# Reordering the first and last batches of a fused token mixer, attention and feed-forward kernel

**Profile.** How to read it: one execution, slowest core, us unless ns; L and a number is a source line. 1 busy time by engine, 2 the same in 40 slices (tenths; PEclk the granted TensorE clock), 3 DMA queues, 4 the chain that set the end, 5 groups by cost and what they waited for, 6 DMA issues and landing times. The chain is left out here.

```text
span 497.0 us, 11727 instructions
## 1 busy us (share of the span) xinstructions
PE 446.2 (90%) x3648; PEld 357.4 (72%) x3648; DVE 400.9 (81%) x1712; ACT 374.9 (75%) x773; POOL 118.3 (24%) x164
## 2 busy tenths in 40 slices
PE   5777799999999999999999999999986946994997
PEld 4655678888888888889888888887765623221996
DVE  2678666898989899898989989899875645999674
ACT  1225856668999999999999999998663645996980
POOL 7013110322423314041240413223131115500000
PEclk9889979999999999999999999999897976998899
DMA  8808546334657556483754828467491002220244
GB/s 243 292 0 101 71 68 103 55 82 62 106 70 90 69 70 99 52 118 51 86 85 56 109 50 109 60 80 90 58 113 12 9 1 42 44 42 0 84 126 124
DMA packets 51442, 39.55 MB, mean 80 GB/s; under 512 B 16787, under 2 KB 50870, under 8 KB 51382
## 3 DMA queue, kind: packets, MB, share of 16 engines
q1 hardware_dynamic: 50406, 37.76, 47.2%
q10 hardware_dynamic: 976, 1.05, 0.7%
HBM read 6.65 MB, written 4.10 MB: 22 GB/s over the span
## 5 line engine op out<-in xcount | busy, mean ns | idle before, releaser
L639 ACT ACTIVATE probs<-ps_t 125x375 f32<-125x375 f32 x250 | 118.0, 481 | 32.8 <-PE ps_t L1435 28.9
L1066 DVE CUSTOM_DVE_ANT_0 masked<-ps_s,causal 125x250 bf16<-125x250 f32 x256 | 91.4, 415 | 0.0
L1062 DVE CUSTOM_DVE_ANT_0 masked<-ps_s,causal 125x125 bf16<-125x125 f32 x256 | 58.5, 285 | 25.5 <-PE ps_s L1411 25.4
L1430 PE MATMUL ps_t<-q_stack,k_stack 98*125 98x250 bf16 x250 | 68.5, 283 | 4.9 <-ACT probs L639 2.3
L503 POOL TENSOR_TENSOR rstd<-var_eps,minus_half 125x2 f32<-125x2 f32 x48 | 33.6, 699 | 154.9 <-DVE var_eps L1046 58.8
L532 POOL TENSOR_TENSOR parts<-rest,parts 128x500 bf16<-128x500 f32 x32 | 35.9, 1122 | 127.6 <-ACT parts L670 127.6
L1348 PE MATMUL bank_a<-w_sb,hid_t 128*125 128x256 f32 x256 | 64.0, 395 | 1.1 <-ACT hid_t L621 1.1
L646 ACT ACTIVATE ps_t<-diagonal 125x375 f32<-125x375 bf16 x110 | 53.5, 487 | 3.1
L1348 PEld LDWEIGHTS bank_a<-w_sb,hid_t 128*125 128x125 f32 x256 | 48.1, 196 | 8.2 <-ACT hid_t L621 1.4
L1432 PE MATMUL ps_t<-q_stack,k_stack 98*125 98x125 bf16 x250 | 53.5, 219 | 0.0
L1410 PE MATMUL ps_s<-k_stack,q_stack 96*125 96x125 bf16 x256 | 47.3, 223 | 6.5 <-DVE score_max L1066 3.3
(11 more groups left out here) (163 smaller groups left out, 979.3 us busy)
## 6 DMA issues: line engine op xcount, KB each, us to landing
q_stack<-parts SPq DMA_DIRECT2D x96, 128.0 KB, 4.2
k_stack<-parts SPq DMA_DIRECT2D x96, 128.0 KB, 4.9
out<-h SPq DMA_DIRECT2D x16, 224.0 KB
n_rows<-f_w_t SPq DMA_DIRECT2D x2, 1024.0 KB, 9.3
h<-x SPq DMA_DIRECT2D x2, 750.0 KB, 10.4
n_rows<-w_t ACTq DMA_DIRECT2D x1, 512.0 KB, 3.4
w_sb<-w_t SPq DMA_DIRECT2D x1, 512.0 KB
max_t<-neg_max SPq DMA_TRANSPOSE x32, 2.3
```

Source lines behind the costliest of these rows:

```text
L639: act.activation(probs[(b.n * GROUPS + g) % 3][:, :, j, :], head_bank(b, h)[0:TT, 0:3 * TT], ACT.Exp, scale=HEAD_DIM ** -0.5).then_inc(s_e ...
L1062: dve.tensor_tensor_reduce(masked[:, j, 0:TT], ps_s[0:TT, 0, j * TT:(j + 1) * TT], causal[:, TT:SEQ], 1.0, LOWEST, ALU.add, ALU.max, score ...
L1066: dve.tensor_tensor_reduce(masked[:, j, TT:], ps_s[0:TT, 1 + j // 2, j % 2 * SEQ:(j % 2 + 1) * SEQ], causal[:, :], 1.0, LOWEST, ALU.add, A ...
L1430: pe.matmul(head_bank(b, h)[0:TT, TT:3 * TT], k[:, 0, :], q, start=not masked_there, stop=False, skip_group_check=True)
```

**Old kernel.**

| | before |
|---|---|
| time, median of 3 runs | 499.71 us (497.38 to 500.18) |
| profiled execution | 498.81 us, span 497.0 us |
| PE busy | 446.2 us (90%) |
| VectorE (DVE) busy | 400.9 us (81%) |
| ScalarE (ACT) busy | 374.9 us (75%) |
| GpSimd (POOL) busy | 118.3 us (24%) |

**Computes.**

```python
# token part
emb   = x.T @ w_emb.T + b_emb                      # 250 x 256
h     = relu(emb @ w1.T + b1)                      # 250 x 512
gates = softmax(h @ w2.T + b2)
y     = emb + emb * gates
h     = layernorm(y) * gamma + beta
# attention on layernorm(h), 16 heads, latent width 128, causal
q_lat = einsum('bqhd,hdl->bhql', q, k_eff);  c_kv = n @ W_dkv.T
h     = h + softmax(causal(q_lat @ c_kv.T / 4)) @ c_kv, taken through v_eff
# feed-forward on layernorm(h): 8-bit quantised, one scale for the whole tensor
h     = h + qlinear(gelu(qlinear(layernorm(h), f_w1, f_b1)), f_w2, f_b2)
```

**Change tried.** No instruction is added or taken away and no tile is resized; the calls in `fill` and `drain` stand in another order on the sync engine, GpSimd, ScalarE, VectorE and TensorE. The steady `step`s are as they were. Some of it: TensorE does the first batch's `logit` ahead of `merged_weights` and `hidden(b[1], 0)` ahead of both; VectorE takes `gate_max(b[0])` ahead of the evictions of the merged weights; ScalarE's four large roundings of the feed-forward weights (`rounded_weights`, `integer_weights`), which stood around batch 1's parts, are spread, with three of them set later, behind the exponentials of batch 0. In the exit, batch 15's latent rows, keys and score products stand earlier among batch 13's and 14's shifted scores, and several `norm2`, `norm2_range` and `residual_moments` change places with attention work.

```diff
@@ -448,11 +448,11 @@
 
             def drain():
                 turned_maxima(b[14], 0)
+                stacked(b[15], 0, 2, s_part3)
                 stacked(b[15], 1, 0, s_part1)
+                stacked(b[15], 1, 2, s_part3)
                 max_rows(b[14], 0)
                 stacked(b[15], 1, 1, s_part2)
-                stacked(b[15], 0, 2, s_part3)
-                stacked(b[15], 1, 2, s_part3)
                 turned_maxima(b[14], 1)
                 max_rows(b[14], 1)
                 turned_maxima(b[15], 0)
...
@@ -724,61 +724,59 @@
                 value_rows(b[0])
                 norm1(b[1])
                 norm_t(b[1])
+                gate(b[2])
+                first_part(b[1], 0)
+                latent(b[1])
                 rounded_weights(0)
-                first_part(b[1], 0)
-                gate(b[2])
                 second_part(b[1], 0)
-                integer_weights(0)
-                latent(b[1])
-                rounded_weights(1)
                 first_part(b[1], 1)
+                second_part(b[1], 1)
+                hidden(b[3], 0)
                 hidden(b[3], 1)
-                integer_weights(1)
-                hidden(b[3], 0)
-                second_part(b[1], 1)
                 value_rows(b[1])
                 norm1(b[2])
-                exponentials(b[0], 0, 4)
+                gate(b[3])
+                exponentials(b[0], 0, 2)
                 norm_t(b[2])
-                exponentials(b[0], 4, 1)
-                gate(b[3])
+                exponentials(b[0], 2, 4)
                 first_part(b[2], 0)
-                exponentials(b[0], 5, 1)
                 latent(b[2])
-                exponentials(b[0], 6, 2)
+                exponentials(b[0], 6, 1)
                 second_part(b[2], 0)
+                exponentials(b[0], 7, 1)
                 first_part(b[2], 1)
                 exponentials(b[0], 8, 2)
+                second_part(b[2], 1)
+                exponentials(b[0], 10, 2)
+                hidden(b[4], 0)
+                exponentials(b[0], 12, 2)
+                attended(b[0], 0)
+                exponentials(b[0], 14, 2)
                 hidden(b[4], 1)
-                exponentials(b[0], 10, 1)
-                hidden(b[4], 0)
-                exponentials(b[0], 11, 2)
-                attended(b[0], 0)
-                exponentials(b[0], 13, 1)
-                second_part(b[2], 1)
-                exponentials(b[0], 14, 2)
+                norm1(b[3])
                 value_rows(b[2])
...
-                exponentials(b[13], 11, 4)
-                attended(b[13], 0)
-                exponentials(b[13], 15, 1)
+                exponentials(b[14], 1, 1)
                 attended(b[13], 1)
-                exponentials(b[14], 0, 8)
+                exponentials(b[14], 2, 9)
                 value_rows(b[15])
-                exponentials(b[14], 8, 4)
+                exponentials(b[14], 11, 1)
                 norm2(b[12])
+                exponentials(b[14], 12, 2)
                 attended(b[14], 0)
-                exponentials(b[14], 12, 4)
+                exponentials(b[14], 14, 2)
                 exponentials(b[15], 0, 2)
                 attended(b[14], 1)
-                exponentials(b[15], 2, 12)
+                exponentials(b[15], 2, 4)
+                norm2(b[13])
+                exponentials(b[15], 6, 8)
                 attended(b[15], 0)
                 exponentials(b[15], 14, 2)
-                norm2(b[13])
+                norm2(b[14])
                 attended(b[15], 1)
-                norm2(b[14])
                 norm2(b[15])
 
             schedule(fill, step, range(6, 16), drain)
...
-                minus_maxima(b[14], 1)
+                maxima(b[15], 0)
                 attention_rows(b[13], 1)
-                maxima(b[15], 0)
-                attention_rows(b[13], 0)
                 maxima(b[15], 1)
                 minus_maxima(b[15], 0)
+                attention_rows(b[13], 0)
                 maxima(b[15], 2)
                 maxima(b[15], 3)
                 minus_maxima(b[15], 1)
+                residual_moments(b[13])
+                attention_rows(b[14], 1)
+                attention_rows(b[14], 0)
                 norm2_range(b[11])
-                attention_rows(b[14], 1)
-                norm2_range(b[12])
-                residual_moments(b[13])
-                attention_rows(b[14], 0)
                 residual_moments(b[14])
                 attention_rows(b[15], 1)
-                norm2_range(b[13])
+                norm2_range(b[12])
                 attention_rows(b[15], 0)
                 residual(b[15])
+                residual_moments(b[15])
+                norm2_range(b[13])
                 norm2_range(b[14])
-                residual_moments(b[15])
                 norm2_range(b[15])
 
             schedule(fill, step, range(6, 16), drain)
...
@@ -1462,22 +1465,22 @@
                 embedding_product(0)
                 embedding_product(1)
                 embedding_bias()
+                hidden(b[0], 0)
                 hidden(b[0], 1)
-                hidden(b[0], 0)
-                pe.wait_ge(s_hx, 3)
-                merged_weights()
+                pe.wait_ge(s_hid[0], 2)
+                hidden(b[1], 0)
                 pe.wait_ge(s_hid[1], 2)
                 logit(b[0], 0)
                 logit(b[0], 1)
-                pe.wait_ge(s_hid[0], 2)
-                hidden(b[1], 0)
+                pe.wait_ge(s_hx, 3)
+                merged_weights()
                 pe.wait_ge(s_gate_exp, 2)
                 embedding_rows(b[0])
+                merged_keys()
                 pe.wait_ge(s_y_gated, 2)
                 hidden(b[1], 1)
                 pe.wait_ge(s_hid[1], 4)
                 logit(b[1], 0)
-                merged_keys()
                 logit(b[1], 1)
                 pe.wait_ge(s_hid[0], 4)
                 norm_t(b[0])
...
+                shifted(b[13], 0, 1)
+                scores(b[13], 3)
                 attend(b[12], 3)
                 shifted(b[13], 1, 2)
                 pe.wait_ge(s_values, 30)
                 norm_t(b[15])
-                pe.wait_ge(s_yt, 26)
-                attended_rows(b[12], 1)
                 scores(b[14], 0)
                 pe.wait_ge(s_n1t, 16)
                 queries(b[15])
+                pe.wait_ge(s_yt, 26)
+                latent(b[15])
+                scores(b[14], 1)
                 shifted(b[13], 3, 2)
+                pe.wait_ge(s_c, 16)
+                attended_rows(b[12], 1)
+                shifted(b[13], 5, 1)
+                pe.wait_ge(s_rest[0], 16)
+                keys(b[15])
+                shifted(b[13], 6, 1)
                 pe.wait_ge(s_attn[1], 13)
                 attended_rows(b[12], 0)
-                scores(b[14], 1)
-                shifted(b[13], 5, 2)
+                shifted(b[13], 7, 1)
+                scores(b[14], 2)
+                shifted(b[13], 8, 2)
                 pe.wait_ge(s_attn[0], 13)
-                latent(b[15])
-                shifted(b[13], 7, 2)
-                pe.wait_ge(s_rest[0], 16)
-                keys(b[15])
```

More of the change, by code:

```diff
@@ L389, in fill @@
                 stacked(b[0], 0, 1, s_part2)
+                stacked(b[0], 1, 0, s_part1)
+                stacked(b[0], 1, 2, s_part3)
+                stacked(b[0], 1, 1, s_part2)
                 stacked(b[0], 0, 2, s_part3)
[L391 to L393 removed]
                 stacked(b[1], 0, 0, s_part1)
[L395 removed]
+                stacked(b[1], 0, 1, s_part2)
+                stacked(b[1], 1, 0, s_part1)
                 turned_maxima(b[0], 0)
                 max_rows(b[0], 0)
+                stacked(b[1], 1, 2, s_part3)
                 stacked(b[1], 1, 1, s_part2)
[L399 to L400 removed]
+                stacked(b[1], 0, 2, s_part3)
                 turned_maxima(b[0], 1)
[L402 removed]
                 max_rows(b[0], 1)
                 stacked(b[2], 0, 0, s_part1)
[L405 removed]
+                stacked(b[2], 1, 1, s_part2)
                 stacked(b[2], 0, 1, s_part2)
                 turned_maxima(b[1], 0)
+                stacked(b[2], 0, 2, s_part3)
                 stacked(b[2], 1, 2, s_part3)
                 max_rows(b[1], 0)
[L410 to L411 removed]
+                stacked(b[2], 1, 0, s_part1)
                 turned_maxima(b[1], 1)
+                max_rows(b[1], 1)
+                stacked(b[3], 1, 0, s_part1)
                 stacked(b[3], 0, 0, s_part1)
[L414 to L415 removed]
                 turned_maxima(b[2], 0)
@@ L542, in fill @@
                 third_part(b[1], 0)
+                third_part(b[1], 1)
                 inverse_root(b[2], 0)
                 inverse_root(b[2], 1)
-                third_part(b[1], 1)
                 inverse_root(b[3], 0)
-                third_part(b[2], 1)
-                inverse_root(b[3], 1)
                 third_part(b[2], 0)
                 clear_rows(0, 3)
-                inverse_root(b[4], 0)
-                third_part(b[3], 1)
-                residual(b[0])
```

(242 more changed lines are left out.)

49 lines of the change are left out of this document (23 added, 26 removed).

**Estimate beforehand.** TensorE was taken as busy nearly every microsecond in the steady steps, so only the two ends, bound by waits along one batch's chain, could give time: 499.7 - 3.5 - 2 = 494.2 us, 8 times in 10 between 488.5 and 500.5 us.

**Effect.** The kernel now needs 0.98% more time.

The changed kernel took 501.79 us (median of 8 runs, 500.27 to 503.74) against 497.52 us for the kernel before in the same comparison: a ratio of 1.0098, 95% interval 1.007 to 1.0125. It is slower by about 1%. Two of the 26 runs of the kernel before that the experiments are held against were disturbed, with a lower granted clock and a longer time, and the ratios leave them out. The changed kernel's profiled execution took 501.8 us, with a span of 499.6 us.

The account below looks back on a forecast made before the run.

Parts of the forecast that it names:

- 3.5 us from the entry: Entry: 1.5 us from batch 0's logits and gate maximum going first, plus 2 us from three roundings moved later.
- 2 us from the exit: Exit: about 2 us from a shorter ScalarE stop, about 1 us from the tail, less about 1 us new waits.
- move behind the first exponentials, into slices in which ScalarE has gaps: Entry, ScalarE: three roundings, some 6 us, leave batch 1's chain; not all comes back, 2 us counted.
- the strongest way to the other side: Entry: roundings make ScalarE late, TensorE waits about 4 us, exit wins nothing: 502.5 us; slower by over 0.5% given 0.13.
- 1.5 us for batch 0's logits and gate maximum ahead of the weight work: Entry: batch 0's logits precede merged weights, VectorE's first gate maximum precedes weight evictions; about 1.5 us gained.
- 2 us for the roundings that leave batch 1's chain: Entry: three of four ScalarE roundings of 2.0 to 2.1 us leave batch 1's chain; 2 us gained.
- 1 us: Exit tail: batch 13's second norm stands ahead of batch 15's last exponentials, taking about 1 us from the tail.

**Why the prediction was wrong.**

I forecast 494.2 us, a gain of 5.5 us from 499.7: 3.5 us from the entry and 2 us from the exit. Measured were 501.79 us, slower by 1% than the kernel before. That one measured 497.52 us beside it, so the number I started from was itself 2.2 us too high.

**Main cause: one GpSimd wait in the new entry.** The change moved ScalarE's last rounding of the second feed-forward weight behind the exponentials of batch 1 (it ends at 108.88 us, before it ended near 63 us), and on GpSimd it moved the memset that waits for that rounding ahead of batch 4's inverse root. GpSimd then sat idle for 6.57 us, up to 108.94 us, did the memset, and started the root at 110.40 us, though the root's input was ready at 103.01 us. VectorE waited 7.01 us for it with the rest of its list behind, TensorE 5.52 us for VectorE's score maxima. With the memset alone put last on GpSimd the kernel took 492.5 us, 9.3 us less than the changed kernel; with the rounding alone put early on ScalarE it took 494.65 us; and with only the rounding, the memset and the GpSimd part that stands ahead of it moved in the kernel before, that one went from 497.42 to 503.82 us. The Trainium skill (Perfetto Trace Analysis, Tensor Engine Instruction) says that GpSimd and VectorE are strict FIFOs; the trace agrees, as a ready 0.69 us root stood 7.4 us behind a wait that has nothing to do with it.

**The step that failed in the entry** was that the roundings could be judged on ScalarE's own list: I took it as the whole of their effect that some 6 us of work "move behind the first exponentials, into slices in which ScalarE has gaps", and did not ask who waits for a rounding's end. The changed order had the answer: `clear_rows(1, 4)`, the memset, waits for both integer weights, and in GpSimd's list it now stands one line above `inverse_root(b[4], 0)`. GpSimd was busy 24% of the span and I left it out of the sum. I named the roundings as the strongest way to the other side, but by ScalarE being late with its parts and exponentials, at 502.5 us; the time was near by luck, the path another. Its sum does not come out either: 499.7 us and 4 us more are 503.7 us, or 502.2 us with the 1.5 us of the first gating kept. With the memset last, ScalarE kept all three late roundings and the kernel was the fastest of all that were timed. That path is not empty, but small: with two of the roundings one behind the other TensorE waited 0.78 us for the exponentials behind them.

**The entry's gain itself was real and about as large as forecast.** From batch 0's to batch 3's eviction of the turned norm rows the changed order needs 55.06 us against 58.83 us before, 3.8 us less; the kernels with the memset last and with the rounding early, which have the same order otherwise, needed 54.94 and 55.15 us, and the kernel before with only the exit changed 58.91 us. Without the GpSimd wait a gain shows in the time: 492.5 against 497.42 us, 4.9 us. Its two parts, as I split them, were not confirmed. The first was 1.5 us for batch 0's logits and gate maximum ahead of the weight work. The first gate exponential starts at 22.27 us in the changed kernel and at 23.34, 21.01 and 23.37 us in three profiled executions with the old entry: no 1.5 us can be read from that, and the first logits now stand behind a 3.0 us wait of TensorE for the inputs of batches 1 to 3. The second was 2 us for the roundings that leave batch 1's chain. From batch 1's eviction to batch 2's the changed order needs 21.08 us against 23.29 us, 2.2 us less, which has that size; but with the last rounding alone taken out of this stretch it was 23.28 us, so that rounding gave nothing. From batch 0 to batch 1 nothing is gained (14.58 and 14.54 us), and from batch 2 to batch 3 1.6 us that I had not counted (19.40 and 21.00 us). Which of the many moves gave these was not tried and stays open.

**The exit's 2 us did not come.** The step that failed was that I took single long waits as if each shortened stop shortened the end. They did shorten, ScalarE's longest from 4.6 to 3.5 us and VectorE's from 6.2 to 3.6 us, but the exit, from the eviction of batch 15's turned norm rows to the feed-forward part, took 57.46 us after 57.04 us. With the new exit alone in the kernel before, the kernel took 496.39 us beside 497.42 us. The comparison as a whole gives a ratio of 1.0002 (0.9977 to 1.0026; the two medians alone give 0.998), so the term is nil within a quarter of a per cent, and 2 us would be 0.4%. TensorE's 3.0 us wait for the last batch's keys was traded for a 3.2 us wait for turned row maxima.

VectorE's list shows why the shorter waits were worth nothing. Before the change, its 6.2 us wait for ScalarE was followed, after 1.3 us of work, by a wait for TensorE's attended values of batch 15. Had the first wait ended sooner, the second would have been longer:

```profile
402.20 0.75 DVE L994 BATCH_NORM_STATS2 bn<-h 125x6 f32<-125x256 f32 x2 [6.18 <-ACT n_rows L688]
...
403.76 0.26 DVE L1087 RECIPROCAL y_recip<-ps_y 125x16 f32<-125x16 f32 x1 [0.26 <-PE ps_y L1457]
```

In the changed kernel VectorE has the earlier work done and waits for the same values:

```profile
406.47 0.26 DVE L1090 RECIPROCAL y_recip<-ps_y 125x16 f32<-125x16 f32 x1 [5.52 <-PE ps_y L1460]
```

From batch 15's eviction to this reciprocal it took 49.04 us before and 49.93 us after, and from there to the feed-forward part 8.00 and 7.53 us. So the tail did get shorter, by 0.5 us where I had counted 1 us (7.41 to 7.59 us in all four kernels with the new exit, 8.00 and 8.03 us in the two with the old), and TensorE's part before it did not. The whole of the old exit took 55.44 us in the kernel in which only the rounding and the memset were moved, 1.6 us less than in the kernel before, so a difference of half a microsecond in the whole exit can't be read from one pair of traces.

**What to carry to other kernels.**

When an order changes on several engines, list for every moved instruction both what it waits for and who waits for its end, and look at what stands behind each waiter in its own queue: a wait on a nearly idle engine can cost as much as one on the busiest if a link of the main chain stands behind it (here 6.57 us of wait on an engine busy 24% of the span, and 9.3 us of time). Housekeeping that waits for another engine's late work (a memset of reused memory, here 1.4 us) belongs behind every link that the next batch needs. Ask of a long wait what its engine would wait for next if it ended sooner: in the exit VectorE would have waited for TensorE instead. After an order is changed, a milestone per batch (here one eviction) shows in one line at which batch the time is lost.

**What the runs showed that was not expected.**

- The loss at TensorE was larger than its longest wait: 5.52 us of idle time, but 8.7 us between batches 3 and 4. Behind the idle time the granted clock of the stretch was 0.73 of full speed, a mean that mixes the two levels (1.2 and 2.4 GHz), and the wider score matmuls (96x250) were recorded at 0.41 to 0.42 us each where those before the hole took 0.27 us. With the memset last the clock of that stretch stayed at 1.00. The clock's share of the 8.7 us was not measured by itself, but the rows give an estimate: a batch's eight hidden-to-logit matmuls took 3.72 us behind the hole and 1.99 us ahead of it (1.7 us), and the four pairs of score matmuls started 0.32 us apart for 0.17 us (0.6 us). The idle time and these 2.3 us make 7.8 of the 8.7 us.
- The opening differs between profiled executions of one and the same order: batch 0's turned norm rows were evicted at 35.88, 34.25 and 31.89 us in three kernels with the same instructions up to there, so a microsecond or two at the start can't be credited to a change from a single pair of traces.
